# Local attention: unit-length queries made on VectorE, exponentials with a plain negative maximum as bias

### What is the reference?

```python
def _layer(x, wqkv, qs, ksc, wo, lg, lb, w1, b1, w2, b2):
    h = shift_token(x)
    q, k, v = jnp.split(h @ wqkv, 3, axis=-1)
    q, k, v = (to_heads(q), to_heads(k), to_heads(v))
    q = l2norm(q) * qs                # t / clip(norm(t), 1e-12)
    k = l2norm(k) * ksc
    q, k = rotary_xpos(q, k)
    # per window: softmax(8 * q k^T + mask) v; a query sees its own block of 64 keys and the one before
    o = local_attention(q, k, v)
    x = x + o @ wo
    h = layernorm(shift_token(x)) * lg + lb
    a, g = jnp.split(h @ w1 + b1, 2, axis=-1)
    return x + (a * gelu(g)) @ w2 + b2
```

### Which lines change?

VectorE now multiplies queries as well as keys with their inverse length, in place, ahead of the transposes (four multiplications a batch for two). The transposes of the queries wait for that instead of for the added terms. The small multiplication of the maximum, its buffer and its semaphore go; the exponential has no scale operand, and its bias is the negative maximum. The order lists of all engines are written anew, with the same programs and the same number of steps of each program.

```diff
--- before.py
+++ after.py
@@ -1077,7 +1077,6 @@
         self.v = [(sb, sb, sb, late)[i](f"v{i}", [P, 2, LHEADS, V_ROW]) for i in range(RING)]
         self.v_middle = [sb(f"v_middle{i}", [P, LHEADS, V_ROW]) for i in range(RING)]
         self.minus_max = [sb(f"minus_max{i}", [P, 2, 2]) for i in range(2)]
-        self.bias = [sb(f"bias{i}", [P, 2, 2]) for i in range(PAIRS)]
         self.prob_q = [sb(f"prob_q{i}", [P, 2, 2, P]) for i in range(PROB_Q_RING)]
         self.prob = [late(f"prob{i}", [P, 2, SEQ]) for i in range(PROB_RING)]
         self.denom = sb("denom", [P, 2, 2, 1])
@@ -1106,14 +1105,14 @@
         self.qkv_done, self.turned, self.scored, self.prob_turned, self.pv_done, self.o_turned, self.out_done = sems(
             "qkv_done", "turned", "scored", "prob_turned", "pv_done", "o_turned", "out_done")
 
-        self.terms_done, self.length_done, self.scaled_k, self.max_found, self.inverted, self.scaled, self.out_written = sems(
-            "terms_done", "length_done", "scaled_k", "max_found", "inverted", "scaled", "out_written")
+        self.terms_done, self.length_done, self.scaled_qk, self.max_found, self.inverted, self.scaled, self.out_written = sems(
+            "terms_done", "length_done", "scaled_qk", "max_found", "inverted", "scaled", "out_written")
 
         self.squared, self.v_ready, self.qk_taken, self.exp_done, self.prob_taken, self.o_ready = sems(
             "squared", "v_ready", "qk_taken", "exp_done", "prob_taken", "o_ready")
         self.ones_made, self.v_middle_in = sems("ones_made"), sems(*(f"v_middle_in{i}" for i in range(RING)))
 
-        self.added, self.held, self.rlength_done, self.bias_made = sems("added", "held", "rlength_done", "bias_made")
+        self.added, self.held, self.rlength_done = sems("added", "held", "rlength_done")
 
     N_TABLE_LOADS, N_TABLES = 4, 1
     N_ROTARY = 8
@@ -1141,10 +1140,6 @@
         if m < LAST:
             return self.misc_bank, slice(0, SEQ)
         return (self.misc_bank, self.pv_bank)[half], slice(P * half, P * half + P)
-
-    def of_queries(self, m, pair):
-
-        return self.rlength[m % T_RING][:, 0:4:2, 2 * pair:2 * pair + 2].rearrange("p t e -> p e t")
 
     def load_tables(self, sp):
         w = self.weights[0]
@@ -1209,10 +1204,7 @@
             if m == 0 and use == 0:
                 pe.wait_ge(*self.turn_free)
             self.misc_bank.take(pe, (self.qk_taken, 4 * m + use + 1))
-            if which:
-                pe.wait_ge(self.scaled_k, 2 * m + 2)
-            else:
-                pe.wait_ge(self.added, 8 * m + 6)
+            pe.wait_ge(self.scaled_qk, 4 * m + 3 + which)
             for p in range(2):
                 for tile in range(2):
                     pair = 2 * (use // 2) + p
@@ -1367,11 +1359,12 @@
                                     AX.X, ALU.add).then_inc(self.length_done, 1)
 
         def to_unit(m, tile):
-            dve.wait_ge(self.rlength_done, 4 * m + 2 * tile + 2)
-            dve.wait_ge(self.added, 8 * m + 4 * tile + 4)
-            x = self.qk[m % 2][:, 2 * tile + 1, :].rearrange("p (h d) -> p h d", d=LHD)
-            r = self.rlength[m % T_RING][:, 2 * tile + 1, :].rearrange("p (h d) -> p h d", d=1).to_broadcast([P, LHEADS, LHD])
-            nc.vector.tensor_tensor(x, x, r, ALU.mult).then_inc(self.scaled_k, 1)
+            for use in (2 * tile, 2 * tile + 1):
+                dve.wait_ge(self.rlength_done, 4 * m + use + 1)
+                dve.wait_ge(self.added, 8 * m + 2 * use + 2)
+                x = self.qk[m % 2][:, use, :].rearrange("p (h d) -> p h d", d=LHD)
+                r = self.rlength[m % T_RING][:, use, :].rearrange("p (h d) -> p h d", d=1).to_broadcast([P, LHEADS, LHD])
+                nc.vector.tensor_tensor(x, x, r, ALU.mult).then_inc(self.scaled_qk, 1)
 
         for m in self.batches(layer):
             split_shifted(m)
@@ -1388,14 +1381,9 @@
         for m in self.batches(layer):
             for pair in range(PAIRS):
                 dve.wait_ge(self.scored, PAIRS * m + pair + 1)
-                at_least(dve, self.bias_made, PAIRS * m + pair - 1)
-                minus_max = self.minus_max[pair % 2][:, :, :]
-                nc.vector.tensor_reduce(minus_max, self.scores.rearrange("p e (t k) -> p e t k", t=2),
+                at_least(dve, self.exp_done, PAIRS * m + pair - 1)
+                nc.vector.tensor_reduce(self.minus_max[pair % 2][:, :, :], self.scores.rearrange("p e (t k) -> p e t k", t=2),
                                         AX.X, ALU.max, negate=True).then_inc(self.max_found, 1)
-                dve.wait_ge(self.max_found, PAIRS * m + pair + 1)
-                at_least(dve, self.exp_done, PAIRS * (m - 1) + pair + 1)
-                dve.wait_ge(self.rlength_done, 4 * m + 3)
-                nc.vector.tensor_tensor(self.bias[pair][:, :, :], minus_max, self.of_queries(m, pair), ALU.mult).then_inc(self.bias_made, 1)
                 yield
 
     def vector(self, dve, layer):
@@ -1484,14 +1472,13 @@
         nc = self.nc
         for m in self.batches(layer):
             for pair in range(PAIRS):
-                act.wait_ge(self.bias_made, PAIRS * m + pair + 1)
+                act.wait_ge(self.max_found, PAIRS * m + pair + 1)
                 at_least(act, self.prob_turned, PAIRS * m + pair - PROB_Q_RING + 1)
                 for e in range(2):
                     for tile in range(2):
                         exp = nc.scalar.activation(self.prob_q[pair % PROB_Q_RING][:, e, tile, :],
                                                    self.scores[:, e, P * tile:P * tile + P], ACT.Exp,
-                                                   bias=self.bias[pair][:, e, tile:tile + 1],
-                                                   scale=self.of_queries(m, pair)[:, e, tile:tile + 1])
+                                                   bias=self.minus_max[pair % 2][:, e, tile:tile + 1])
                 exp.then_inc(self.exp_done, 1)
                 yield
 
@@ -1541,8 +1528,7 @@
 
         def invert_length(m, use):
 
-            at_least(pool, self.exp_done, PAIRS * (m - T_RING + 1))
-            at_least(pool, self.scaled_k, 2 * (m - T_RING + 1))
+            at_least(pool, self.scaled_qk, 4 * (m - T_RING + 1))
             pool.wait_ge(self.length_done, 4 * m + use + 1)
             at_least(pool, self.rlength_done, 4 * (m - 1) + use + 1)
             nc.gpsimd.tensor_scalar(self.length2_held[:, use, :], self.length2[:, use, :], SQ_FLOOR, None,
@@ -1933,134 +1919,130 @@
 ORDERS = {
...
-        "1, weigh1 1, score1 1, weigh1 2, gated5 1, weigh1 1, gated5 1, weigh1 1, gated6 1, score1 1, weigh1 2, "
-        "gated6 1, score1 1, weigh1 2, gated5 1, weigh1 3, gated5 1, busy2 2, weigh1 1, busy2 3, weigh1 1, gated6 1, "
-        "weigh1 2, gated7 1, gated6 2, gated7 1, busy2 1, gated6 1, busy2 1, gated7 1, busy2 1, gated6 1, gated7 10, "
-        "busy2 3, gated7 1, busy2 13"),
...
+        "2, gated5 1, turns1 1, weigh1 1, score1 1, weigh1 2, gated5 1, weigh1 1, gated5 1, weigh1 1, gated6 1, "
+        "score1 1, weigh1 1, gated5 1, weigh1 1, score1 1, weigh1 2, gated6 1, weigh1 3, gated5 1, busy2 2, weigh1 1, "
+        "busy2 3, weigh1 1, gated6 1, weigh1 2, gated7 1, gated6 1, gated7 1, gated6 1, busy2 2, gated6 1, gated7 1, "
+        "busy2 2, gated7 1, gated6 1, gated7 7, busy2 1, gated7 2, busy2 2, gated7 1, busy2 12"),
...
```

### What does the profiler show before the change?

How to read it: one execution, slowest core, us unless ns; L and a number is a source line. 1 busy time by engine, 2 the same in 40 slices (tenths; PEclk the granted TensorE clock), 3 DMA queues, 4 the chain that set the end, 5 groups by cost and what they waited for, 6 DMA issues and landing times.

```text
span 421.7 us, 10458 instructions; the slowest of 8 cores (418.0 to 421.7 us)
## 1 busy us (share of the span) xinstructions
PE 398.2 (94%) x3804; PEld 281.9 (67%) x3804; DVE 322.6 (77%) x732; ACT 287.8 (68%) x573; POOL 184.9 (44%) x289
## 2 busy tenths in 40 slices
PE   9899788999997999999999899999999998999898
PEld 8655344558875677575545667777877676778687
DVE  5798599874157475979998978989888895975565
ACT  1346577785335476767589688898998888989632
POOL 6378453001010031213376959582949392752022
PEclk9999899999999999999999999999999999999999
DMA  6764124200002012113002061101010101010000
GB/s 165 181 169 85 40 73 138 51 2 0 2 0 66 13 30 53 44 41 78 5 3 79 2 146 72 40 2 40 13 30 0 40 2 40 2 40 15 2 14 26
DMA packets 26946, 19.44 MB, mean 46 GB/s; under 512 B 4208, under 2 KB 23664, under 8 KB 26896
## 3 DMA queue, kind: packets, MB, share of 16 engines
q1 hardware_dynamic: 24304, 17.59, 16.3%
q10 hardware_dynamic: 2592, 1.18, 1.1%
HBM read 8.60 MB, written 0.52 MB: 22 GB/s over the span
## 4 chain that ended last, share of the span: by engine, by line
PE 58%; DVE 14%; POOL 9%; issue 7%; ACT 5%; SPq 4%; DMA 3%; POOLq 0%; DVEq 0%; ACTq 0%
PE psum L85 17%; PE psum L593 5%; PE psum L1919 4%; POOL local_qk L1539 4%; DVE attention_row_max L631 4%; POOL local_rlength L1551 4%; PE psum L546 4%; PE psum L576 3%; PE psum L1798 3%; PE psum L1297 2%; SPq L290 2%; DVE local_terms L1363 2%; PE psum L1318 2%; PE psum L1272 2%; PE psum L881 2%
## 5 line engine op out<-in xcount | busy, mean ns | idle before, releaser
L631 DVE TENSOR_REDUCE attention_row_max<-psum 128x2 f32<-128x512 f32 x128 | 82.6, 685 | 22.3 <-PE psum L546 21.4
L675 ACT ACTIVATE attention_prob<-psum 128x512 f32<-128x512 f32 x128 | 72.7, 598 | 30.3 <-PE psum L576 27.1
L1539 POOL TENSOR_TENSOR local_qk<-local_terms 128x256 f32<-128x256 f32 x64 | 45.3, 730 | 29.0 <-DVE local_terms L1363 28.7
L1551 POOL TENSOR_TENSOR local_rlength<-local_length_held,base_minus_half 128x8 f32<-128x8 f32 x32 | 53.4, 1669 | 2.7
L1491 ACT ACTIVATE local_prob_q<-psum,local_bias,local_rlength 128x128 f32<-128x128 f32 x128 | 48.3, 462 | 4.7 <-DVE local_bias L1398 4.2
L85 PE MATMUL psum<-network_hid,network_h_parts 128*128 128x512 f32 x192 | 48.0, 400 | 0.9 <-DVE network_whole L976 0.9
L85 PE MATMUL psum<-local_w_qkv_parts,local_shifted_parts 128*128 128x512 f32 x144 | 45.7, 426 | 1.1 <-DVE local_terms L1363 0.4
L546 PE MATMUL psum<-attention_k_stack,attention_q_stack 64*128 64x256 bf16 x256 | 41.8, 276 | 4.8 <-DMA attention_k_stack<-attention_qk_part 2.6
L576 PE MATMUL psum<-attention_q_stack,attention_k_stack 64*128 64x256 bf16 x256 | 41.5, 275 | 2.1 <-ACT attention_prob L675 1.4
L1363 DVE TENSOR_TENSOR local_terms<-psum,local_rotary 128x512 f32<-128x512 f32 x64 | 41.0, 683 | 1.3 <-ACT local_squares L1450 1.2
L85 PEld LDWEIGHTS psum<-network_hid,network_h_parts 128*128 128x128 f32 x192 | 35.0, 188 | 10.3 <-issue 2.1
(11 more groups left out here) (223 smaller groups left out, 938.0 us busy)
## 6 DMA issues: line engine op xcount, KB each, us to landing
attention_q_stack<-attention_qk_part SPq DMA_DIRECT2D x48, 64.0 KB, 2.0
attention_k_stack<-attention_qk_part SPq DMA_DIRECT2D x30, 64.0 KB, 2.0
local_v_middle<-local_v SPq DMA_DIRECT2D x12, 132.0 KB, 2.4
local_w_qkv<-in_local_w_qkv SPq DMA_DIRECT2D x2, 768.0 KB, 6.8
attention_k_stack<-attention_qk_part ACTq DMA_DIRECT2D x18, 64.0 KB, 2.3
network_whole<-in_ffn_h SPq DMA_DIRECT2D x1, 1024.0 KB, 7.5
network_hid<-in_ffn_h SPq DMA_DIRECT2D x1, 1024.0 KB, 5.5
gated_w<-in_gated_w SPq DMA_DIRECT2D x2, 384.0 KB, 4.3
```

What stands on the lines that cost most here:

```text
L631: self.nc.vector.tensor_reduce(self.row_max[m % 2][:, :, 2 * u + e], self.scores_q[e], AX.X, ALU.max).then_inc(self.max_found, 1)
L675: self.nc.scalar.activation(self.prob[u % 4][:, e, :, :], self.scores_k[e], ACT.Exp, scale=float(HD) ** -0.5).then_inc(self.exp_done, 1)
L1539: nc.gpsimd.tensor_tensor(to[:, :, e, :], own[:, :, e, :], other[:, :, 1 - e, :], ALU.add).then_inc(self.added, 1)
L1551: nc.gpsimd.tensor_tensor(self.rlength[m % T_RING][:, use, :], self.length2_held[:, use, :], self.consts["minus_half"][:, 0:LHEADS], ALU.p ...
```

### What were the times without the change?

| what | value |
|---|---|
| time, median of 3 runs | 425.94 us (423.09 to 464.07) |
| profiled execution: its own time | 423.55 us |
| profiled execution: span of the slowest core | 421.7 us (cores 418.0 to 421.7) |
| TensorE busy | 398.2 us, 94% |
| VectorE busy | 322.6 us, 77% |
| ScalarE busy | 287.8 us, 68% |
| GpSimd busy | 184.9 us, 44% |
| chain that ended last | TensorE 58%, VectorE 14%, GpSimd 9%, issue 7%, ScalarE 5% |

### What happened to the run time?

New time over old: 0.9955, so close to no change.

The kernel after takes 422.83 us (median of 22 runs) against 424.95 us of the kernel before (22 runs): the ratio is 0.9955, with a 95% interval of 0.994 to 0.997, or 1.9 us less. The 1.9 us hold for executions taken side by side: in the two later groups, taken for the experiments, the kernel before had medians of 423.01 and 423.33 us, and the kernel after was not run again beside it.

What follows compares the result with a forecast made beforehand. TensorE was taken to bound the local layers. Loop minus 2.6 to 3.8 us, queries plus 2, fuller VectorE plus 1, summed as about minus 1; new lists another 1 to 2 less: 423.0 us, range 416.0 to 429.0.

Steps and rivals of the forecast that it cites:

- the new lists: Order lists of all engines, written anew: may bring another 1 to 2 us less, no place named.
- Its own terms for the operations: Local layers: 2.6 to 3.8 us less at most from scores to exponentials, 2 us more for queries' transposes, 1 for VectorE.
- That TensorE's waits decide: Local layers: TensorE, busy 18.7 to 19.9 of 20 us, bounds; the change acts only through its waits and the order lists.
- The exponentials: the step that failed: ScalarE's exponentials in the local layers: left at their length, so no gain was counted.
- The queries: Queries' transposes wait behind GpSimd's power and a multiplication: about 1 us more at each local layer's start, 2 us together.
- a fuller VectorE: Local layers: VectorE gains 5.9 us of work, mostly hidden in idle time; delayed maxima cost about 1 us.
- The loop: Scores to maximum, bias, exponentials, next scores: about 0.2 us shorter, 13 to 19 times, 2.6 to 3.8 us less at most.
- The rival: Queries' transposes hold TensorE 1.5 us in each of 8 batches: about 436 us; chance 0.06 for slower by over 2%.

### Why was the prediction right, and where a step of it missed?

The forecast was 423.0 us: by its sum 1 us less from the changed operations (a shorter loop between scores, maximum and exponentials, against dearer queries) and 1 to 2 us less from the new lists. The measured time is 422.83 us, 1.9 us less. The total was right; how it comes about was only partly so, and that the total came out is in part luck. The forecast lay 2.9 us below a starting time of 425.94 us (3 executions), which came out at 424.95 (22 executions). Its own terms for the operations, minus 2.6 to 3.8 us and plus 3, add up to between plus 0.4 and minus 0.8 us, not minus 1. And two large effects that it did not have, 4.1 us won by the new operations and 3.8 us lost by the new lists, nearly cancel in the local layers.

**Main cause.** Most of the 1.9 us comes from the order lists ahead of the changed operations, in the network before the second attention. From its first product to its last transpose the kernel took 87.1 us and now takes 85.7. Under the new lists the old operations take 85.8 us there; with the front lists of before the new operations take 87.1. TensorE's matmuls waited 3.8 us there on one core of the kernel before and 3.1 in the kernel after, and its busy time fell from 83.3 to 82.7 us. The prediction gave the lists 1 to 2 us, without naming a place; their front part gains 1.4. All the new lists with the old operations made the kernel 3.8 us slower, so as a term of its own for the whole set of lists that figure did not hold.

The front lists also have a price that the prediction did not name. With them 34 to 59% of the cores fell below full clock, in the traces nearly always between 10 and 70 us, and with the old ones 12 to 16%; in the kernel after such a core took 419.8 us in the median and a full-clock core 417.15. On full-clock cores the change gains 1.85 us (419.0 to 417.15). How much of the front's gain reaches the slowest core is open.

**That TensorE's waits decide.** The prediction took TensorE as the limit, and other engines' work as mostly hidden. The first held, the second in part. The change gives TensorE the same work. 11.6 us of ScalarE's busy time moved the local layers by 0.7 or 3.3 us, and VectorE's 16 multiplications of queries, also 11.6 us (16 times 0.722), moved them by 2.1 us, never by their own size. What such work is worth depends on the order. With the lists of before, the shorter exponentials saved about 0.7 us of 159.7, little more than the scatter between cores; with the new lists, putting their scale operand back cost 3.3 us of 159.4.

**The exponentials: the step that failed.** The prediction left them at their length. They fell from 462 to 372 ns each, 128 of them, and ScalarE's busy time from 287.8 to 275.9 us. A scale operand that held nothing but ones made them 468 ns again, so the length hangs on the per-partition operand and not on its values. The Trainium skill, in "ScalarE: Activation LUTs", section "What ACT_TABLE_LOAD costs", says that each per-partition pointer operand of an activation adds about 93 ns. These traces agree, with 90 ns between two such operands and one. This term was missing from the sum. It is the largest of the changed operations: with only the operand put back, the local layers and the tail took 3.7 us more, and the whole time 2.8 us more by the medians or 4.8 by the ratios to the kernel before.

**The queries.** The prediction allowed 2 us for their later transposes, at the two layer starts, and 1 us for a fuller VectorE. Leaving their multiplications and the wait out made the local layers 2.1 us shorter (157.3 for 159.4). The size was about right. The place is not shown to be the layer starts: TensorE's matmuls waited twice for a scaled query or key, 0.6 us between 235 and 260 us and 0.4 us between 260 and 290 us. Where the rest of the 2.1 us lies is not shown. VectorE's busy time rose by 3.4 us (322.6 to 326.0), where 5.9 were forecast. The small bias multiplications were counted with their median of 0.165 us, 5.3 us in all, but some took up to 0.716 us, and together they were 7.1 us of the kernel before:

```profile
L1398 DVE TENSOR_TENSOR local_bias<-local_minus_max,local_rlength 128x4 f32<-128x4 f32 x32 | 7.1, 222 | 1.1
```

**The loop.** 2.6 to 3.8 us were forecast at most for taking out the 0.165 us multiplication and its handover. That removal was not run alone. Under the new lists the old operations took 163.5 us in the local layers; without the bias multiplication, and with the queries multiplied, but with the exponentials still long, 162.7. That is a net of 0.8 us, of two kernels whose cores overlap (162.9 to 164.1 and 161.9 to 163.2). With the 2.1 us that the queries cost it would leave about 2.9 us for the loop, an estimate that adds effects of different kernels.

**Where the local gain went.** Under the new lists the operations are worth 4.1 us in the local layers: 163.5 with the old ones, 159.4 with the new. Yet the layers took 159.7 us in the kernel before. The new lists are slower there by 3.8 us for the old operations. That they place scores and query transposes for the new ones is a likely reason, which no run shows. So the local layers gain only 0.3 us in the end, and 0.5 us more comes in the tail behind the last maximum, where both the shorter exponential and the missing multiplication were needed. How far the lists had to change for the new operations, and how far another order could keep more of the 4.1 us, stays open: no other lists were tried.

**The rival.** The way to a slower kernel was that queries' transposes hold TensorE in each batch, 436 us. That would have been 12 us; multiplications, later transposes and all cost 2.1 us, and TensorE's matmuls waited for scaled queries or keys twice, not in each batch.

### What carries over to other kernels?

Count the per-partition operands of short activations: on a 128-column tile one operand is a fifth of the instruction, and a factor applied beforehand on another engine takes that fifth away (here 11.6 us of ScalarE for 11.6 us of VectorE, less the small bias multiplications). When a change comes with a new order of the whole program, cut the trace at landmarks that both kernels have before crediting the operations: here most of the gain lay ahead of every changed line. Look at how many cores keep their clock, too: an order that is faster on a full-clock core can lose part of that on the slowest one. The worth of freed time on an engine belongs to an order, not to the engine: the same 11.6 us brought about 0.7 us under one order and 3.3 us under another.

### What did the runs show of the hardware?

- An exponential from PSUM to SBUF of 128 columns takes 460 to 468 ns with bias and scale per partition, 371 to 373 ns with the bias alone. The four kernels of this study with one operand and the four with two agree, whatever the scale held.
- Within one execution TensorE's clock dips on some cores and not on others. In the profile after, one core's granted clock was 0.91 between 20 and 60 us (full clock in most of it, the lower level in the rest) and its span 420.5 us, while the full-clock cores took 416.0 to 417.4. As the slowest core sets the time, the lines of such a core are a poor base for differences of 2 us.
- How often it dips goes with the order of the first instructions, though the operations are the same: 84 of 544 cores with one set of front lists, 228 of 456 with the other. What in the order does it is not shown.
